# Tile-major attention steps in a decoder kernel: two heads' scores in row tiles, four heads' values in column tiles, and the state rows in two rings of three

## The chip, the core and the metric

The kernel runs on one core of a Trainium2 chip. The metric is the device time of one execution in microseconds (us), from the first to the last instruction, with what little lies around it. Five engines run their own instruction lists in order and wait for each other by semaphores: TensorE (PE, matrix products), VectorE (DVE), ScalarE (ACT), GpSimd (POOL) and SyncE (SP, which only issues transfers).

## The reference, cut to what matters

One decoder layer over four sequences of 512 tokens, width 512: attention with 16 heads of 32, a selective state space mixer whose output is gated by the normed tokens, and a mixture of 16 experts.

```python
# attention, 16 heads of 32, causal
scores = einsum('bhqd,bhkd->bhqk', q, k) / sqrt(HD)
attn = softmax(where(causal, -inf, scores))
out = einsum('bhqk,bhkd->bhqd', attn, v)

# state space: 512 channels, 16 states, 512 tokens in order
dA = exp(d_t * A)
state = state * dA + (d_t * u_t) * B_t     # B_t, C_t: 16 numbers for each token
y_t = (state * C_t).sum(n)

# experts: top 6 of 16, and a shared one
```

## The kernel before, in words

There are two phases. The mixer phase does attention, the state space and the routing for all four sequences (batches); the expert phase, behind it, is not touched.

The mixer phase is one list of steps. A step is (b, g, s): batch b, group g of 0 to 3, and s of 0 to 15; n counts them through, 64 for each batch and 256 in all (`LAST`). Each engine walks the same list in its own loop and does in each step a few pieces of work with an offset of n that is written out by hand, so that the pieces of neighbouring steps overlap across engines. A step has two halves that have nothing to do with each other, and an addition:

- One head and one block of 128 queries of attention. Group g holds four heads; step s is head j and query block t. Before, `j, t = divmod(s, 4)`: all four blocks of a head, then the next head. A block t attends to (t + 1) * 128 keys, so the widths run 128, 256, 384, 512. `scores` (PE) makes one product of 32 rows (the head's width) and adds the causal mask with a second product, into one of two PSUM banks `SC`; `row_max` (DVE) takes the maxima, `softmax` (ACT) the exponentials into `prob`; `transposes` (PE) turns t + 1 blocks into the bank `TB`, `copy_probT` (ACT) copies them to `probT`, and `values` (PE) makes t + 1 products with `vg` into 32 partitions of the bank `OB`.
- One state of the recurrence for 128 channels (the channels of group g, the state s). SP loads the row of B and of C for that state, spread to 128 partitions, into `bcn`; POOL multiplies `dBu = du * B` (`scan_input`), ACT makes the decay into a PSUM bank `DA` (`decay`), DVE runs the recurrence over 512 tokens (`scan`, into `hst`), POOL multiplies by C into `hC` (`c_product`), and PE adds hC, transposed, into the bank `Y` (`sum_states`, four transposes).
- Fills: `fills(b, g, s)` is a table that puts the other PE work of the old, the own and the next batch in chosen steps: projections q, k, v, rotations rq and rk, output `wo`, transposes `ln1`, `ln3`, `gate`, convolution input `ctx`, `norm` and so on. They all go through one PSUM bank `F`, so a fill waits until ACT or DVE has drained the one before.

In a step PE does, in this order: scores(n + 1), transposes(n - 1), values(n - 2), the fill, sum_states(n - 3). At the first sum of a group stands `skip_term`, which waits until ACT has copied `Y` of the group before (`keep_states`, in ACT's step s = 3, behind the copy of `OB` in step 2, `keep_attention`).

Three shapes of PE's array occur, as the profile writes them: 32\*128 for scores (32 rows), 128\*32 for values (32 columns), and 128\*128 for the rest. The matrix data are float32; the mask product is bfloat16. A float32 product is issued as two instructions (two passes), a transpose as one.

Of the kernel before, what the change touches and what calls it, by code (L numbers as in the profile page):

```python
# [42 lines left out]
BR = 4  # L43
RD = 3
RH = 4
# [79 lines left out]
def mixer_phase(nc, sem, bank, cst, x_d, ctx_d, cst_d, par_d, wqkv_d, wo_d, inw_d, xpw_d,  # L125
                dtw_d, gate_d, bc_d, slots0_d, slots_d, xn_d, out_d, counts, slot, entry, s_slot, s_slots):
    with ExitStack() as st:
# [38 lines left out]
        bcn = sb("bcn", [P, BR, 2, S])  # L166
        dBu = sb("dBu", [P, RD, S])
# [5 lines left out]
        prob = sb("prob", [P, 2, S])  # L173
        probT = sb("probT", [P, 2, S])
# [47 lines left out]
        s_bc = [sem(f"s_bc{i}") for i in range(BR)]  # L222
# [57 lines left out]
        with nc.Block() as block:  # L280

            @block.sync
            def _(sp):
# [5 lines left out]
                def load_states(n):  # L289
                    b, g, s = n // (NG * STEPS), n // STEPS % NG, n % STEPS  # L290
                    if g == 0 and s == 0:
                        sp.wait_ge(s_bcst, 16 * b + 16)
                    if n >= BR:
                        sp.wait_ge(s_hC, n - BR + 1)
                        sp.wait_ge(s_dBu, n - BR + 1)
                    src = bc_d[b, :, :].rearrange("(r n) s -> n r s", r=2)[s:s + 1, :, :]
                    sp.dma_start(bcn[:, n % BR, :, :], src.to_broadcast([P, 2, S])).then_inc(s_bc[n % BR], 16)

# [46 lines left out]
            def _(pool):  # L345
# [8 lines left out]
                def scan_input(n):  # L354
                    e = n // STEPS % NG
                    if n % STEPS == 0:
                        pool.wait_ge(s_du, n // STEPS + 1)
                    pool.wait_ge(s_bc[n % BR], 16 * (n // BR) + 16)
                    if n >= RD:
                        pool.wait_ge(s_scan, n - RD + 1)  # L360
                    pool.tensor_tensor(dBu[:, n % RD, :], du[:, e, :], bcn[:, n % BR, 0, :], ALU.mult).then_inc(s_dBu, 1)  # L361

                def c_product(n):
                    pool.wait_ge(s_scan, n + 1)
                    if n >= RH:
                        pool.wait_ge(s_sum, n - RH + 1)
                    pool.tensor_tensor(hC[:, n % RH, :], hst[:, n % RD, :], bcn[:, n % BR, 1, :], ALU.mult).then_inc(s_hC, 1)  # L367

# [33 lines left out]
            def _(act):  # L402
# [25 lines left out]
                def softmax(n):  # L428
                    s = n % STEPS
                    w = (s % NT + 1) * P  # L430
                    act.wait_ge(s_nmx, n + 1)
                    if n >= 2:
                        act.wait_ge(s_tp, n - 1)
                    if s == 0 and n >= 2 * STEPS:
                        act.wait_ge(s_rinv, n // STEPS - 1)
                    act.activation(prob[:, n % 2, 0:w], SC[n % 2][:, 0:w], ACT.Exp, bias=nmx[:, s:s + 1],  # L436
                                   accum_out=rsum[:, n // STEPS % 2, s:s + 1]).then_inc(s_prob, 1)

                def copy_probT(n):
                    w = (n % NT + 1) * P  # L440
                    act.wait_ge(s_tp, n + 1)
                    if n >= 2:
                        act.wait_ge(s_pv, n - 1)
                    act.activation(probT[:, n % 2, 0:w], TB[:, 0:w], ACT.Copy).then_inc(s_pt, 1)

                def keep_attention(i):
                    act.wait_ge(s_pv, (i + 1) * STEPS)
# [54 lines left out]
                for b, g, s in steps():  # L502
# [73 lines left out]
            def _(v):  # L576
# [20 lines left out]
                def row_max(n):  # L597
                    w = (n % NT + 1) * P
# [3 lines left out]
                def scan(n):  # L602
# [4 lines left out]
                    v.tensor_tensor_scan(hst[:, n % RD, :], DA[n % 2][:, :], dBu[:, n % RD, :], 0.0, ALU.mult, ALU.add).then_inc(s_scan, 1)  # L607
# [29 lines left out]
                def reciprocal(i):  # L637
# [6 lines left out]
                    v.tensor_copy(rrep[:, :, :, :], rinv[:, :].rearrange("p (j t) -> p t j", t=NT).unsqueeze(3).to_broadcast(  # L644
# [138 lines left out]
                for b, g, s in steps():  # L783
# [3 lines left out]
                    if 0 <= n < LAST:  # L787
                        row_max(n)
                        scan(n)
# [108 lines left out]
            def _(pe):  # L898
# [3 lines left out]
                def scores(n):  # L902
                    b, g, s = n // (NG * STEPS), n // STEPS % NG, n % STEPS
                    j, t = divmod(s, NT)
                    r = slice(j * HD, (j + 1) * HD)
                    if s == 0:
                        drained(pe, "rk", b, g)
                    if n >= 2:
                        pe.wait_ge(s_prob, n - 1)
                    w = (t + 1) * P  # L910
                    here = qk[r, (b * NG + g) % QR, :, :]
                    pe.matmul(SC[n % 2][:, 0:w], here[:, 0, t * P:w], here[:, 1, 0:w], start=True, stop=False)  # L912
                    pe.matmul(SC[n % 2][:, t * P:w], identb[:, :], maskb[:, :], start=False, stop=True).then_inc(s_sc, 1)

                def transposes(n):
# [3 lines left out]
                    for k in range(n % NT + 1):  # L919
                        ins = pe.transpose(TB[:, k * P:(k + 1) * P], prob[:, n % 2, k * P:(k + 1) * P], ident)  # L920
                    ins.then_inc(s_tp, 1)

                def values(n):
                    i, s = divmod(n, STEPS)
                    j, t = divmod(s, NT)
                    pe.wait_ge(s_pt, n + 1)
                    if s == 0:
# [598 lines left out]
```

## Time and profile before

| | |
|---|---|
| median of 3 runs | 2296.15 us (2293.01 to 2296.62) |
| the profiled execution | 2296.11 us, its span 2294.3 us |
| mixer's 256 steps | 106.7 to 1187.9 us of the span |
| expert phase | about 1255 us to the end |
| PE, POOL, DVE, ACT busy over the span | 93%, 55%, 50%, 40% |
| granted clock of PE, mean over the span | 0.938 of full |

The table's steps were placed by the recurrence: a batch runs from its first scan to the first scan of the next. Busy shares are means over stages of different limits. A PE that is busy is not a PE at its peak: ends of products are modelled, so distances are taken from one start to the next.

### The profile page before, as it was taken

Reading aid. Unit: us, or ns where it says so; the run is one execution under the profiler, and the core shown is the slowest. Engines: PE = TensorE matmul, PEld = TensorE weight load, DVE = VectorE, ACT = ScalarE, POOL = GpSimd, SP = SyncE. Lnnn points to the kernel's source line nnn. Section 1 sums busy time; section 2 is a strip of 40 time slices with the busy share of each in tenths; the row PEclk is TensorE's granted clock in tenths of the full one; section 3 lists DMA queues with packets and bytes.
Section 4 is the critical chain, followed back from the end, with each engine's and each line's share of the span. In section 5 each row is a group of like instructions: output and inputs, shape, how many; then the busy total and the mean of one; then the engine's idle time right before and its main releaser. Section 6 shows DMA issues by size and latency. Waiting matters only on the chain. (4 is left out here: it accounts for less than half of the span.)

```text
span 2294.3 us, 37407 instructions
## 1 busy us (share of the span) xinstructions
PE 2132.3 (93%) x12520; PEld 1593.4 (69%) x12521; DVE 1138.2 (50%) x1905; ACT 920.5 (40%) x2053; POOL 1256.6 (55%) x1177
## 2 busy tenths in 40 slices
PE   4799999999999999999984699999999999999998
PEld 1365555565555655556542589999999999999997
DVE  3255645666467675576543334344443444444442
ACT  1344454554545445445531323233333433343332
POOL 0176666665678766787773465444444444444443
PEclk8999799987999899998876799999999999999999
DMA  3255546364454654545531435455455555445543
GB/s 114 80 164 165 144 126 175 114 180 132 127 173 111 185 142 133 149 109 160 154 97 45 162 61 125 83 112 115 111 115 116 132 132 114 111 113 148 118 83 57
DMA packets 124700, 286.08 MB, mean 125 GB/s; under 512 B 14032, under 2 KB 14160, under 8 KB 121056
## 3 DMA queue, kind: packets, MB, share of 16 engines
q1 hardware_dynamic: 89024, 208.02, 30.5%
q0 software_dynamic: 35568, 76.70, 17.7%
q8 instruction: 57, 0.93, 0.2%
q14 instruction: 51, 0.42, 0.1%
HBM read 238.18 MB, written 47.84 MB: 125 GB/s over the span
## 5 line engine op out<-in xcount | busy, mean ns | idle before, releaser
L361 POOL TENSOR_TENSOR dBu<-du,bcn 128x512 f32<-128x512 f32 x256 | 326.7, 1276 | 228.0 <-DMA bcn<-bc_scratch 201.7
L367 POOL TENSOR_TENSOR hC<-hst,bcn 128x512 f32<-128x512 f32 x256 | 332.6, 1300 | 88.0 <-DVE hst L607 81.6
L607 DVE TENSOR_TENSOR_SCAN hst<-bank,dBu 128x512 f32<-128x512 f32 x256 | 310.9, 1215 | 108.4 <-POOL dBu L361 72.1
L1420 PE MATMUL bank<-xh,w1h 128*128 128x256 f32 (+1 forms) x1728 | 275.6, 281 | 6.1 <-issue 6.1
L1420 PE MATMUL bank<-xl,w1h 128*128 128x256 f32 (+1 forms) x1728 | 276.0, 282 | 0.0
L1420 PE MATMUL bank<-xh,w1l 128*128 128x256 f32 (+1 forms) x1728 | 275.2, 281 | 0.0
L1368 DVE TENSOR_TENSOR a<-bank,silu 128x256 f32<-128x256 f32 (+1 forms) x216 | 91.3, 423 | 361.6 <-ACT silu L1293 361.6
L1235 POOL DMA_INDIRECT out<-y,gone x142 | 228.4, 1609 | 55.3 <-issue 41.2
L1420 PEld LDWEIGHTS bank<-xh,w1h 128*128 128x128 f32 (+1 forms) x1728 | 234.3, 180 | 14.8 <-issue 10.2
L436 ACT ACTIVATE prob<-bank,nmx 128x128 f32<-128x128 f32 (+3 forms) x256 | 133.2, 520 | 276.4 <-DVE nmx L600 265.8
L912 PE MATMUL bank<-qk 32*128 32x128 f32 (+3 forms) x512 | 223.3, 518 | 13.0 <-ACT prob L436 12.9
L1420 PEld LDWEIGHTS bank<-xh,w1l 128*128 128x128 f32 (+1 forms) x1728 | 232.1, 180 | 0.0
L1420 PEld LDWEIGHTS bank<-xl,w1h 128*128 128x128 f32 (+1 forms) x1728 | 231.3, 180 | 0.0
L1214 POOL COPY gone<-gone 128x2 uint32<-128x2 uint32 x71 | 15.1, 213 | 362.1 <-PE bank L1408 238.9
L932 PE MATMUL bank<-probT,vg 128*32 128x128 f32 x1280 | 206.9, 297 | 0.0
L426 ACT ACTIVATE bank<-delta,aneg 128x512 f32<-128x512 f32 x256 | 176.1, 688 | 71.6 <-DVE hst L607 71.5
L1225 POOL DMA_INDIRECT xg<-xn_scratch,gidx x144 | 152.0, 1056 | 86.3 <-POOL gidx L1220 59.7
L1432 PE MATMUL bank<-w2h,ah 128*128 128x512 f32 (+1 forms) x432 | 180.3, 417 | 9.0 <-DVE al L1370 8.7
L1293 ACT ACTIVATE silu<-bank 128x256 f32<-128x256 f32 (+1 forms) x216 | 81.8, 379 | 263.9 <-PE bank L1420 263.8
L952 PEld LDWEIGHTS bank<-cst,hC 128*128 128x128 f32 x1024 | 129.8, 152 | 76.6 <-issue 62.7
L952 PE MATMUL bank<-cst,hC 128*128 128x128 f32 x1024 | 175.0, 298 | 5.2 <-POOL hC L367 5.1
L1432 PE MATMUL bank<-w2h,al 128*128 128x512 f32 (+1 forms) x432 | 172.5, 399 | 0.0
(166 smaller groups left out, 3450.6 us busy)
## 6 DMA issues: line engine op xcount, KB each, us to landing
bcn<-bc_scratch SPq DMA_DIRECT2D x256, 512.0 KB, 4.9
raw<-in_w SPq DMA_DIRECT2D x18, 1408.0 KB
wqkv<-in_wqkv SPq DMA_DIRECT2D x16, 768.0 KB, 7.6
raw<-in_w SPq DMA_DIRECT2D x18, 512.0 KB
xa<-in_x SPq DMA_DIRECT2D x4, 1024.0 KB, 8.5
xb<-in_x SPq DMA_DIRECT2D x4, 1024.0 KB, 8.7
out<-xb SPq DMA_DIRECT2D x4, 1024.0 KB, 7.2
xn_scratch<-ln SPq DMA_DIRECT2D x4, 1024.0 KB, 8.9
```

The costliest lines, as they stand in the source:

```text
L361: pool.tensor_tensor(dBu[:, n % RD, :], du[:, e, :], bcn[:, n % BR, 0, :], ALU.mult).then_inc(s_dBu, 1)
L367: pool.tensor_tensor(hC[:, n % RH, :], hst[:, n % RD, :], bcn[:, n % BR, 1, :], ALU.mult).then_inc(s_hC, 1)
L426: act.activation(DA[n % 2][:, :], delta[:, e, :], ACT.Exp, scale=aneg[:, e, n % STEPS:n % STEPS + 1]).then_inc(s_dA, 1)
L436: act.activation(prob[:, n % 2, 0:w], SC[n % 2][:, 0:w], ACT.Exp, bias=nmx[:, s:s + 1], accum_out=rsum[:, n // STEPS % 2, s:s + 1]).then_i ...
L607: v.tensor_tensor_scan(hst[:, n % RD, :], DA[n % 2][:, :], dBu[:, n % RD, :], 0.0, ALU.mult, ALU.add).then_inc(s_scan, 1)
L912: pe.matmul(SC[n % 2][:, 0:w], here[:, 0, t * P:w], here[:, 1, 0:w], start=True, stop=False)
L932: ins = pe.matmul(OB[j * HD:(j + 1) * HD, t * P:(t + 1) * P], vg[:, i % QR, k, j * HD:(j + 1) * HD], probT[:, n % 2, k * P:(k + 1) * P], s ...
L952: ins = pe.matmul(Y[:, t * P:(t + 1) * P], hC[:, n % RH, t * P:(t + 1) * P], ident, start=False, stop=False, is_transpose=True, skip_group ...
L1225: pool.indirect_dma_start(out=xg[i][:, :], out_offset=None, in_=xn_d[:, :], in_offset=bass.IndirectOffsetOnAxis(ap=gidx[:, i:i + 1], axis= ...
L1235: pool.indirect_dma_start(out=out_d[:, :], out_offset=bass.IndirectOffsetOnAxis(ap=tokens[:, i:i + 1], axis=0), in_=y[i][:, :], in_offset= ...
L1420: ins = pe.matmul(dst, wp[par][:, k, off + o:off + o + m], xp[:, k, :], start=(i == 0), stop=(i == 3 * NK - 1))
L1432: ins = pe.matmul(DOWN[t][:, :], ap[0:m, c, t * P:(t + 1) * P], wp[par][0:m, c, :], start=(c == 0 and j == 0), stop=(c == 2 and j == 2))
```

## The change

Attention in a group now goes block by block: step s is block t = s // 4 and head j = s % 4. Four steps in a row have the same width.

- In every second step PE makes the scores of two heads, in one visit: first the masks of both, then both heads' products, whose 32 rows lie next to each other (`SC[0]` and `SC[1]`). DVE takes two maxima behind the scan (before: one, ahead of it), ACT does two softmaxes behind the copy of `probT`.
- Values of four heads are made together, every fourth step, at the end of the step: for each key block the four heads' products one after another, each in its own 32 columns. `probT` has five buffers (before two), `prob` three.
- transposes(n - 2) stands where transposes(n - 1) stood, and sum_states(n - 2) where sum_states(n - 3) stood.
- The loads of B and C are apart: `bn` and `cn`, three buffers each (before: `bcn`, four of both). SP issues load_b(n + 1) and load_c(n - 1) in step n; 512 transfers of half the size take the place of 256.
- POOL does c_product(n - 1) ahead of scan_input(n + 1); `dBu` has two buffers (before three), `hC` three (before four).

```diff
-BR = 4
+BR = 3
+RU = 2
 RD = 3
-RH = 4
+RH = 3
+RP = 3
+RT = 5
...
+                def load_b(n):
+                    b, s = n // (NG * STEPS), n % STEPS
+                    if n % (NG * STEPS) == 0:
                         sp.wait_ge(s_bcst, 16 * b + 16)
                     if n >= BR:
+                        sp.wait_ge(s_dBu, n - BR + 1)
+                    sp.dma_start(bn[:, n % BR, :], bc_d[b, s:s + 1, :].to_broadcast([P, S])).then_inc(s_bn[n % BR], 16)
+
+                def load_c(n):
+                    b, s = n // (NG * STEPS), n % STEPS
+                    if n >= BR:
...
                 for b, g, s in steps():
                     n = number(b, g, s)
-                    if 0 <= n < LAST:
-                        load_states(n)
+                    if 0 <= n + 1 < LAST:
+                        load_b(n + 1)
+                    if 0 <= n - 1 < LAST:
+                        load_c(n - 1)
...
-                    if n >= RD:
-                        pool.wait_ge(s_scan, n - RD + 1)
-                    pool.tensor_tensor(dBu[:, n % RD, :], du[:, e, :], bcn[:, n % BR, 0, :], ALU.mult).then_inc(s_dBu, 1)
+                    pool.wait_ge(s_bn[n % BR], 16 * (n // BR) + 16)
+                    if n >= RU:
+                        pool.wait_ge(s_scan, n - RU + 1)
+                    pool.tensor_tensor(dBu[:, n % RU, :], du[:, e, :], bn[:, n % BR, :], ALU.mult).then_inc(s_dBu, 1)
...
+                    if 0 <= n - 1 < LAST:
+                        c_product(n - 1)
                     if 0 <= n + 1 < LAST:
                         scan_input(n + 1)
-                    if 0 <= n - 1 < LAST:
-                        c_product(n - 1)
...
-                    if 0 <= n < LAST:
+                    if 0 <= n - 2 < LAST:
+                        copy_probT(n - 2)
+                    if n % 2 == 0 and 0 <= n < LAST:
                         softmax(n)
-                    if 0 <= n - 1 < LAST:
-                        copy_probT(n - 1)
+                        softmax(n + 1)
...
                     if 0 <= n < LAST:
+                        scan(n)
+                    if n % 2 == 0 and 0 <= n < LAST:
                         row_max(n)
-                        scan(n)
+                        row_max(n + 1)
...
+                    t = s // HG
+                    w = (t + 1) * P
+                    if n >= 2:
+                        pe.wait_ge(s_prob, n)
+                    for i in range(2):
+                        pe.matmul(SC[i][:, t * P:w], identb[:, :], maskb[:, :], start=True, stop=False, skip_group_check=True)
                     if s == 0:
                         drained(pe, "rk", b, g)
...
+                    for i in range(2):
+                        j = s % HG + i
+                        here = qk[j * HD:(j + 1) * HD, (b * NG + g) % QR, :, :]
+                        pe.matmul(SC[i][:, 0:w], here[:, 0, t * P:w], here[:, 1, 0:w], start=False, stop=True,
+                                  skip_group_check=True).then_inc(s_sc, 1)
...
                     for k in range(t + 1):
-                        ins = pe.matmul(OB[j * HD:(j + 1) * HD, t * P:(t + 1) * P], vg[:, i % QR, k, j * HD:(j + 1) * HD],
-                                        probT[:, n % 2, k * P:(k + 1) * P], start=(k == 0), stop=(k == t))
+                        for j in range(HG):
+                            ins = pe.matmul(OB[j * HD:(j + 1) * HD, t * P:(t + 1) * P], vg[:, i % QR, k, j * HD:(j + 1) * HD],
+                                            probT[:, (q * HG + j) % RT, k * P:(k + 1) * P], start=(k == 0), stop=(k == t),
+                                            skip_group_check=True)
...
-                    if 0 <= n + 1 < LAST:
-                        scores(n + 1)
-                    if 0 <= n - 1 < LAST:
-                        transposes(n - 1)
+                    if n % 2 == 0 and 0 <= n < LAST:
+                        scores(n)
                     if 0 <= n - 2 < LAST:
-                        values(n - 2)
+                        transposes(n - 2)
                     for name in fills(b, g, s):
                         fill(name)
-                    if 0 <= n - 3 < LAST:
-                        sum_states(n - 3)
+                    if 0 <= n - 2 < LAST:
+                        sum_states(n - 2)
+                    if n % HG == 1 and 0 <= n - HG - 1 < LAST:
+                        values(n // HG - 1)
```

PE before, at the end of a group, in steps that have no fill. L912 are the scores, L913 the mask, L920 the transposes of `prob`, L932 the values, L952 the sums of `hC`; a product of two passes stands as one row entry here.

```order
L912 MATMUL bank<-qk 128x384
L913 MATMUL bank<-maskb,identb 128x128
L920 MATMUL bank<-cst,prob 128x128
L932 MATMUL bank<-probT,vg 32x128 x4
L952 MATMUL bank<-cst,hC 128x128 x4
L912 MATMUL bank<-qk 128x512
L913 MATMUL bank<-maskb,identb 128x128
L920 MATMUL bank<-cst,prob 128x128 x2
L932 MATMUL bank<-probT,vg 32x128
L952 MATMUL bank<-cst,hC 128x128 x4
```

PE now, in the same place. The lines have moved: L930 scores, L924 masks, L938 transposes, L951 values, L972 sums.

```order
L930 MATMUL bank<-qk 128x512 x2
L938 MATMUL bank<-cst,prob 128x128 x4
L972 MATMUL bank<-cst,hC 128x128 x4
L938 MATMUL bank<-cst,prob 128x128 x4
L972 MATMUL bank<-cst,hC 128x128 x4
L924 MATMUL bank<-maskb,identb 128x128 x2
L930 MATMUL bank<-qk 128x128 x2
L938 MATMUL bank<-cst,prob 128x128 x4
L972 MATMUL bank<-cst,hC 128x128 x4
L938 MATMUL bank<-cst,prob 128x128 x4
L972 MATMUL bank<-cst,hC 128x128 x4
L951 MATMUL bank<-probT,vg 32x128 x16
```

Before, each step went from 32 rows to full, to 32 columns and back to full. Now four steps hold two visits to 32 rows and one to 32 columns, and nothing but transposes lies between an even step's last sums and the next odd step's fill.

PE now, at the start of a group (L1007 is the fill `norm`, L962 the skip term that waits for ACT's copy of `Y`):

```order
L951 MATMUL bank<-probT,vg 32x128 x16
L924 MATMUL bank<-maskb,identb 128x128 x2
L930 MATMUL bank<-qk 128x128 x2
L938 MATMUL bank<-cst,prob 128x128
L1007 MATMUL bank<-cst,rrep 128x128 x4
L962 MATMUL bank<-diagD,u 128x128 x4
L972 MATMUL bank<-cst,hC 128x128 x4
```

ACT before at the same place (L450 copies `OB`, L426 is the decay, L436 the softmax, L444 the copy of `probT`, L456 the copy of `Y`):

```order
L450 ACTIVATE ao<-bank 128x512
L426 ACTIVATE bank<-delta,aneg 128x512
L436 ACTIVATE prob,rsum<-bank,nmx 128x384
L444 ACTIVATE probT<-bank 128x256
L456 ACTIVATE yT<-bank 128x4x128
```

ACT now (L462, L438, L456, L448, L468 in the same order of meaning: `OB`, decay, `probT`, softmax, `Y`):

```order
L462 ACTIVATE ao<-bank 128x512
L438 ACTIVATE bank<-delta,aneg 128x512
L456 ACTIVATE probT<-bank 128x128
L448 ACTIVATE prob,rsum<-bank,nmx 128x128 x2
L468 ACTIVATE yT<-bank 128x4x128
```

The skip term has moved on PE from step 3 of a group to step 2, behind `norm`, while ACT's copy of `Y`, for which it waits, is still in its step 3.

## Rows read from the trace of the kernel before

**Rows 1.** Busy time by stretch: the four batches, then groups 2 and 3 of batch 1.

```profile
core 0: us, PE busy (x) PEld busy (x) DVE busy (x) ACT busy (x) POOL busy (x), PEclk, DMA share, GB/s
106.70:362.20 255.50, 243.79 (x1217) 143.72 (x1217) 151.78 (x197) 125.48 (x301) 167.26 (x133) 0.93 0.52 151
362.20:649.00 286.80, 280.57 (x1366) 166.69 (x1366) 180.02 (x287) 136.85 (x327) 178.31 (x141) 0.91 0.51 145
649.00:928.70 279.70, 271.51 (x1367) 161.75 (x1366) 184.48 (x288) 136.56 (x327) 200.36 (x165) 0.95 0.53 150
928.70:1187.90 259.20, 244.34 (x1219) 146.75 (x1219) 158.07 (x243) 123.97 (x304) 195.25 (x161) 0.88 0.52 142
504.70:586.50 81.80, 77.97 (x319) 44.70 (x319) 54.70 (x104) 31.95 (x76) 47.78 (x38) 0.78 0.47 132
586.50:649.00 62.50, 62.50 (x337) 37.50 (x335) 37.16 (x52) 34.80 (x80) 39.29 (x31) 1.00 0.47 130
```

**Rows 2.** Groups by line, 100 to 1150 us: two of PE's lines.

```profile
L932 PE MATMUL bank<-probT,vg 128*32 128x128 f32 x1220 | 194.0, 294 | 0.0
L952 PE MATMUL bank<-cst,hC 128*128 128x128 f32 x972 | 164.0, 295 | 3.0 <-POOL hC L367 2.9
```

**Rows 3.** Timeline of PE, steps without a fill (start us, us, what).

```profile
643.05 0.91 PE L912 MATMUL bank<-qk 32*128 32x384 f32 x2
...
644.17 1.06 PE L932 MATMUL bank<-probT,vg 128*32 128x128 f32 x8
645.16 0.66 PE L952 MATMUL bank<-cst,hC 128*128 128x128 f32 x4
645.75 1.12 PE L912 MATMUL bank<-qk 32*128 32x512 f32 x2
646.80 0.23 PE L913 MATMUL bank<-maskb,identb 128*128 128x128 bf16 x1
646.87 0.39 PE L920 MATMUL bank<-cst,prob 128*128 128x128 f32 x2
647.18 0.41 PE L932 MATMUL bank<-probT,vg 128*32 128x128 f32 x2
647.52 0.66 PE L952 MATMUL bank<-cst,hC 128*128 128x128 f32 x4
648.11 0.48 PE L912 MATMUL bank<-qk 32*128 32x128 f32 x2
648.52 0.23 PE L913 MATMUL bank<-maskb,identb 128*128 128x128 bf16 x1
...
652.75 0.91 PE L912 MATMUL bank<-qk 32*128 32x384 f32 x2
```

**Rows 4.** Groups by line and shape on ACT, 100 to 1150 us.

```profile
L426 ACT ACTIVATE bank<-delta,aneg 128x512 f32<-128x512 f32 x247 | 169.9, 688 | 53.2 <-DVE hst L607 53.0
L436 ACT ACTIVATION_READ_ACCUMULATOR prob<-bank,nmx 128x1 f32 x246 | 48.2, 196 | 0.0
L436 ACT ACTIVATE prob<-bank,nmx 128x128 f32<-128x128 f32 x62 | 22.2, 358 | 69.7 <-DVE nmx L600 59.7 <-PE bank L920 9.9
L444 ACT ACTIVATE probT<-bank 128x128 f32<-128x128 f32 x62 | 16.8, 271 | 15.2 <-PE bank L920 15.2
L456 ACT ACTIVATE yT<-bank 128x512 f32<-128x512 f32 x15 | 9.0, 598 | 23.2 <-PE bank L952 23.2
```

**Rows 5.** The same view on POOL and DVE.

```profile
L367 POOL TENSOR_TENSOR hC<-hst,bcn 128x512 f32<-128x512 f32 x243 | 316.0, 1300 | 88.0 <-DVE hst L607 81.6 <-PE bank L952 6.2
L361 POOL TENSOR_TENSOR dBu<-du,bcn 128x512 f32<-128x512 f32 x245 | 312.5, 1276 | 214.9 <-DMA bcn<-bc_scratch 188.6 <-issue 12.2 <-PE bank L952 7.2
L607 DVE TENSOR_TENSOR_SCAN hst<-bank,dBu 128x512 f32<-128x512 f32 x245 | 297.5, 1214 | 87.8 <-POOL dBu L361 54.8 <-ACT bank L426 18.5 <-issue 14.3
L121 POOL DMA_INDIRECT slots_scratch<-entry,slot x48 | 48.0, 1000 | 7.8 <-issue 6.7
```

**Rows 6.** DMA issues (KB each, median us to landing).

```profile
bcn<-bc_scratch SPq DMA_DIRECT2D x256, 512.0 KB, 4.9
```

More of the change, by code:

```diff
@@ L165, in mixer_phase @@
         t_abs, t_exp, t_w = soft[:, 0, :], soft[:, 1, :], soft[:, 2, :]
-        bcn = sb("bcn", [P, BR, 2, S])
-        dBu = sb("dBu", [P, RD, S])
+        bn = sb("bn", [P, BR, S])
+        cn = sb("cn", [P, BR, S])
+        dBu = sb("dBu", [P, RU, S])
         hst = sb("hst", [P, RD, S])
@@ L172, in mixer_phase @@
         vg = sb("vg", [P, QR, NT, P])
-        prob = sb("prob", [P, 2, S])
-        probT = sb("probT", [P, 2, S])
+        prob = sb("prob", [P, RP, S])
+        probT = sb("probT", [P, RT, S])
         ao = sb("ao", [P, NG, S])
@@ L221, in mixer_phase @@
         s_bcst = sem("s_bcst")
-        s_bc = [sem(f"s_bc{i}") for i in range(BR)]
+        s_bn = [sem(f"s_bn{i}") for i in range(BR)]
+        s_cn = [sem(f"s_cn{i}") for i in range(BR)]
         s_x2st = sem("s_x2st")
@@ L429, in softmax @@
                     s = n % STEPS
-                    w = (s % NT + 1) * P
+                    w = (s // HG + 1) * P
                     act.wait_ge(s_nmx, n + 1)
-                    if n >= 2:
-                        act.wait_ge(s_tp, n - 1)
+                    if n >= RP:
+                        act.wait_ge(s_tp, n - RP + 1)
                     if s == 0 and n >= 2 * STEPS:
                         act.wait_ge(s_rinv, n // STEPS - 1)
-                    act.activation(prob[:, n % 2, 0:w], SC[n % 2][:, 0:w], ACT.Exp, bias=nmx[:, s:s + 1],
+                    act.activation(prob[:, n % RP, 0:w], SC[n % 2][:, 0:w], ACT.Exp, bias=nmx[:, s:s + 1],
                                    accum_out=rsum[:, n // STEPS % 2, s:s + 1]).then_inc(s_prob, 1)
                 def copy_probT(n):
-                    w = (n % NT + 1) * P
+                    w = (n % STEPS // HG + 1) * P
                     act.wait_ge(s_tp, n + 1)
-                    if n >= 2:
-                        act.wait_ge(s_pv, n - 1)
-                    act.activation(probT[:, n % 2, 0:w], TB[:, 0:w], ACT.Copy).then_inc(s_pt, 1)
+                    if n >= RT:
+                        act.wait_ge(s_pv, (n - RT) // HG + 1)
+                    act.activation(probT[:, n % RT, 0:w], TB[:, 0:w], ACT.Copy).then_inc(s_pt, 1)
                 def keep_attention(i):
-                    act.wait_ge(s_pv, (i + 1) * STEPS)
+                    act.wait_ge(s_pv, (i + 1) * NT)
                     if i >= NG:
@@ L597, in row_max @@
                 def row_max(n):
-                    w = (n % NT + 1) * P
+                    w = (n % STEPS // HG + 1) * P
                     v.wait_ge(s_sc, n + 1)
@@ L606, in scan @@
                         v.wait_ge(s_hC, n - RD + 1)
-                    v.tensor_tensor_scan(hst[:, n % RD, :], DA[n % 2][:, :], dBu[:, n % RD, :], 0.0, ALU.mult, ALU.add).then_inc(s_scan, 1)
+                    v.tensor_tensor_scan(hst[:, n % RD, :], DA[n % 2][:, :], dBu[:, n % RU, :], 0.0, ALU.mult, ALU.add).then_inc(s_scan, 1)
                 def row_stats(kind, src, t):
@@ L918, in transposes, with values @@
                         pe.wait_ge(s_pt, n)
-                    for k in range(n % NT + 1):
-                        ins = pe.transpose(TB[:, k * P:(k + 1) * P], prob[:, n % 2, k * P:(k + 1) * P], ident)
+                    for k in range(n % STEPS // HG + 1):
+                        ins = pe.transpose(TB[:, k * P:(k + 1) * P], prob[:, n % RP, k * P:(k + 1) * P], ident)
                     ins.then_inc(s_tp, 1)
[L923 to L927, printed above, removed]
+                def values(q):
+                    i, t = divmod(q, NT)
+                    pe.wait_ge(s_pt, q * HG + HG)
+                    if t == 0:
                         drained(pe, "v", i // NG, i % NG)
@@ L1021, in fill @@
                         if b * NG + i >= QR:
-                            pe.wait_ge(s_pv, (b * NG + i - QR + 1) * STEPS)
+                            pe.wait_ge(s_pv, (b * NG + i - QR + 1) * NT)
                         ins = project(b, i, 2)
```

21 lines of the change are left out of this document (4 added, 17 removed).

## The prediction, made before the changed kernel ran

> **What bounds the kernel now.** I first read the busy time by batch. In each of the four batches PE is busy 94 to 98% of the time, POOL 62 to 75%, DVE and ACT less [rows 1]. Group 3 of batch 1 is the cleanest stretch: PE busy for all of its 62.5 us at the full clock, POOL for 39.3 [rows 1]. Since a busy PE may hide waits, I looked next at the idle time ahead of PE's lines: none ahead of the values and 3.0 us ahead of the sums in 1050 us, while POOL stands idle 214.9 us for B and C rows to land [rows 2, 5]. So in the mixer's 1081 us PE sets the pace nearly everywhere, and the others wait for it or beside it. The clock is the second thing to see: its mean is 0.93, 0.91, 0.95 and 0.88 in the four batches [rows 1]. As it has two levels, 2.4 and 1.2 GHz, the time at the lower is twice the shortfall: 36 + 52 + 28 + 62 = 178 us. There PE does in 178 us what takes 89 at the upper level, so the mixer holds 1081 - 89 = 992 us of work at full clock.
>
> **What a step costs on PE.** Four steps without a fill run from 643.05 to 652.75: 2.43 us each [rows 3]. From start to start within them: eight passes of values take 0.99 us and two take 0.34, so a pass is 0.108 and a visit has 0.12 on top; two transposes take 0.31, that is 2 x 0.108 and 0.10 on top; four sums 0.59, so 0.16 on top; scores of width 512 take 1.05 and of 128 take 0.41, so 128 columns of one pass are 0.107 and the visit has 0.20 on top; the mask is 0.07 [rows 3]. What is on top stands at each place where the array's shape changes: 0.16 and 0.20 into and out of the 32 rows, 0.10 and 0.12 into and out of the 32 columns. That is 0.58 a step.
> The Trainium skill (TensorEngine Tiling, Key Properties) says that a change of tiling mode drains TensorE, but a change of tile within a mode does not, and that tiles work independently. The four surcharges agree with the first half; no row here shows two tiles side by side.
>
> **The change, part by part** (minus is faster).
>
> *Fewer changes of shape.* Four steps had 4 x 0.58 = 2.32 us of surcharges. Now they have two visits to scores (0.36 each) and one to values (0.22), 0.94. That saves 1.38 us, in 64 such fours: **-88 us**. It needs nothing but the new order, and I hold it for the surest term.
>
> *Values in four column tiles.* All values passes are 64 x 20 x 0.108 = 138 us. The products keep their number, but each now follows one in another column tile. No row shows what that gives. One end: all four tiles run together, a quarter is left, -104. The nearest row is the string of passes in one tile, each 0.108 behind the last, which would give 0. The other end: each change of tile costs what a change of shape does, 0.12 for each of 640 products, +77. I take half, **-69**: a product's two passes must follow each other in their own tile, and with issue in order only the second pass of one and the first of the next can lie side by side.
> By the Trainium skill (TensorE: Matmul & The Clock Gate, Measured speedup vs the span model), three column tiles ran 2.38 times as fast; by that figure, as an estimate, 138 us would become 58 and the term -80.
>
> *Scores in two row tiles.* These passes are 64 x 20 x 0.107 = 137 us. In a pair of heads, of four passes one can hide behind its neighbour: **-34**, between 0 and -69 (both heads wholly together), or +26 if the second head pays the 0.20 of a visit, 128 times.
>
> *The clock's share.* Of the 992 us at full clock 89 are done at the lower level, 9%; what is saved there counts twice. On 191 us saved: **-17**.
>
> *Skip term.* It moved ahead by a step on PE, but ACT's copy of the bank Y did not. From the end of the last group's values ACT has to do the copy of OB (as the copy of Y, 0.60), a decay 0.69, a copy of probT 0.27, two softmaxes of 0.36 + 0.20, and the copy of Y 0.60: 3.3 us [rows 4]. PE has in that time two masks, the entry of 0.16, the scores of two heads at width 128 (0.41 + 0.21), one transpose (0.21) and norm's eight passes (0.87): 2.0 us [rows 3]. The wait of 1.3 us at 15 groups' starts is **+19**. All sums and scores behind it on PE wait too; if PE reaches the place late it is 0, if every softmax is late by a scan, some +40.
>
> *Short cover behind a fill.* Fills share one bank. Between two of them PE had sums, scores, mask, transposes and values: 2.43 us on average. From an even to an odd step it now has sums and transposes only: 0.43 + 2.5 x 0.108 = 0.70. The drain is a copy of 0.60 [rows 4] behind two softmaxes. Behind a fill of 3.4 us (eight passes of width 512) the softmaxes are over and nothing waits; for shorter ones they count. Two softmaxes are 1.1 us at the least width and more at the others [rows 4]; with the maxima ahead of them I estimate 2.5 from the scores' end, and the copy makes 3.1. PE comes to the next fill after 0.27 of transposes, the fill and 0.70. With ln1 and ln3 (0.43 us, four in even steps of a batch) it waits 1.7, with rq and rk (1.7 us, eight) 0.4. That is 10 a batch, and as the first and last batch lack some of them, 3.3 batches: **+33**, between 0 and +60.
>
> *Rings and queues.* POOL needs 1.28 + 1.30 = 2.58 us a step [rows 5]. SP issues load_c behind load_b, when dBu of three steps earlier is done, two POOL steps ahead of its use: 5.2 us against a landing of 4.9 for the whole [rows 6]. So the wait for rows mostly goes; it was beside PE, so 0. If two transfers a step landed twice as late, POOL's turn would be (9.8 + 2.6) / 3 = 4.1 us, just the mixer's mean of 4.2. dBu with two buffers and c_product first leaves DVE less slack: between dBu(n) and c_product(n) POOL now has 2.6 us of its own work (before 5.1), and the scan takes 1.2 of it [rows 5]. Maxima that wait for scores now stand ahead of the next scan. All this is hidden while POOL idles a third of the time.
>
> *Floors.* It is not hidden where POOL or DVE come up. In groups 0 and 1 of batches 2 and 3 POOL has 16 x 2.58, twelve slot writes of 1.16, and five other products of 1.3: 62 us [rows 5], against some 55 left to PE. In group 2 DVE alone is busy 54.7 of 81.8 us [rows 1] in pieces that PE waits for in turn. I give back **+20**, bounds 0 and +60.
>
> Sum: -88 - 69 - 34 - 17 + 19 + 33 + 20 = -136. From the profiled execution's 2296.1 us, which is the median of the runs as well, that gives **2160 us**; the expert phase and the ends are unchanged.
>
> **Rivals.**
> *The tiles do not overlap.* The string of passes in one tile [rows 3] is the only thing shown. Then -88 - 8 (clock) + 19 + 33 = -44: 2252 us.
> *They overlap fully.* -88 - 104 - 69 - 24 + 19 + 33 = -233; the floors give back more, I take their +60: 2123 us.
> *A change of tile costs like a change of shape.* 640 x 0.12 and 128 x 0.20 come to +103 on top of -44: 2355 us, slower. It decides at 44 / 768 = 0.06 us for each change. Against it: the two passes of a values product need two weight loads and still follow at 0.108 [rows 3].
> *The clock falls.* Group 2 of batch 1, with most of its steps short of fills, ran at a mean of 0.78, group 3 at 1.00 [rows 1]. A PE with less to do could spend more time at 1.2 GHz. Each further us there costs half; 272 us beyond the 178 would undo the gain and end at 2296. Against it: the fills stay and lie closer together in time. The Trainium skill (TensorE: Matmul & The Clock Gate, HAM oscillation) warns of just this: gaps in PE's work throttle it.
>
> **How the numbers follow.** Half overlap 0.57, at 2160, its own range 2115 to 2210 (skip term, cover and floors between about half of their bounds); full overlap 0.12; none 0.18; dear tiles 0.06; the clock 0.07. From 2100 to 2262 some 8 in 10 lie: most of half and of full overlap, and two thirds of none. A change under 0.2%, 4.6 us, cannot be told from none here. Slower takes the dear tiles and half of the last case, same a little of "none" and the last: faster 0.86, same 0.04, slower 0.10.
>
> **What would show it.** PE's timeline in steps without a fill: four steps near 9.7 - 1.4 - 1.1 - 0.5 = 6.7 us from start to start; values groups of 32 passes in 1.9 us (half), 3.6 (none) or 1.0 (full); pairs of scores at 512 with starts 0.43 apart, one of them near 0. At a group's start a wait of about 1.3 us ahead of the skip term, released by ACT. POOL's wait for rows down from 215 us to a small part. Time at 1.2 GHz near 180 us. The forecast is wrong if values passes stay 0.108 apart, if PE shows idle time of over 100 us, or if the lower clock takes over 250 us.

## The result, and the profile after

The changed kernel took 2255.69 us (median of 4, 2252.52 to 2257.01) against 2296.39 for the kernel before on the same chip: a ratio of 0.9821, 95% interval 0.9804 to 0.9838. It is 41 us faster, outside the uncertainty, inside the predicted range of 2100 to 2262, but less than a third of the 136 us that were forecast. The number is nearest to the rival without overlap (2252), and that rival is not what happened.

First the mixer's steps as one stretch (span, busy PE, PEld, DVE, ACT, POOL, clock, DMA share), placed as the batches of [rows 1] were:

```profile
109.00:1141.60 1032.60, 847.55 (x5146) 535.44 (x5146) 697.29 (x1011) 513.37 (x1256) 744.90 (x599) 0.86 0.48 154
```

It went from 1081 to 1033 us; the rest of the program took 5 us more. PE is busy for 848 us where it was busy for 1040 in the four batches [rows 1], so it now stands idle 185 us, before 41. The mean clock is 0.86: 2 x 0.14 x 1033 = 289 us at 1.2 GHz, before 178.

PE's timeline at the end of a group, as in [rows 3]:

```profile
609.09 0.86 PE L951 MATMUL bank<-probT,vg 128*32 128x128 f32 x24 [1.28 <-ACT probT L456]
609.88 0.28 PE L924 MATMUL bank<-maskb,identb 128*128 128x128 bf16 x2
610.10 1.13 PE L930 MATMUL bank<-qk 32*128 32x512 f32 x4
611.16 0.66 PE L938 MATMUL bank<-cst,prob 128*128 128x128 f32 x4
...
619.56 1.61 PE L951 MATMUL bank<-probT,vg 128*32 128x128 f32 x32
621.11 0.29 PE L924 MATMUL bank<-maskb,identb 128*128 128x128 bf16 x2
```

The tiles run fully side by side. Twenty-four passes of values take 0.79 us from start to start, where 24 x 0.108 and the visit's 0.12 would make 2.71, and a quarter of the passes with the visit 0.77. The scores of two heads at width 512 take 1.06 us, where one head took 1.05 [rows 3]. So TensorE did what the best rival assumed.

But the steps did not get shorter by as much, and here not at all. Four steps without a fill, from the masks at 609.88 to those at 621.11, take 11.23 us; the same place took 9.70 before [rows 3], and the prediction expected 6.7. Below are the two stretches as one row each (columns as above), first now and then before:

```profile
609.88:621.11 11.23, 8.65 (x81) 6.24 (x77) 10.29 (x16) 6.94 (x16) 9.56 (x8) 0.85 0.40 133
643.05:652.75 9.70, 9.70 (x60) 5.85 (x59) 8.00 (x14) 6.23 (x17) 7.23 (x6) 1.00 0.50 149
```

PE was busy without a gap before; now it waits 2.6 us and falls to the lower clock (the 32 passes of values at 619.56 take 1.55 us from start to start). DVE is busy for 10.29 of the 11.23 us and POOL for 9.56. Already before, DVE's 8.00 us in this place were more than the 6.7 that were expected.

What took the gain back are, for the larger part, waits. Idle time ahead of PE's lines, by what ended it (line, tiles, count, busy, mean ns, idle us and releasers), 106 to 1145 us, the longer ones:

```profile
L938 PE MATMUL bank<-cst,prob 128*128 128x128 f32 x638 | 135.5, 316 | 16.3 <-ACT probT L456 16.1
L988 PE MATMUL bank<-lnT,wqkv 128*128 128x512 f32 x224 | 117.2, 672 | 23.0 <-DVE cacc L693 8.3 <-ACT delta L477 8.3 <-ACT qk L487 6.3
L951 PE MATMUL bank<-probT,vg 128*32 128x128 f32 x1248 | 55.6, 314 | 21.9 <-ACT probT L456 21.9
L962 PE MATMUL bank<-diagD,u 128*128 128x128 f32 x128 | 21.3, 319 | 28.0 <-ACT yT L468 28.0
L1021 PE MATMUL bank<-gw,cacc 128*128 128x16 f32 x96 | 20.9, 374 | 18.2 <-ACT cacc L487 18.2
L978 PE MATMUL bank<-cst,ln 128*128 128x128 f32 x96 | 16.2, 295 | 22.0 <-ACT qk L487 12.5 <-ACT vg L494 4.9 <-ACT cacc L487 4.6
```

Most of the releasers are ACT: copies of probT, the copy of Y ahead of the skip term (L962), and drains of the bank that the fills share (L487, L477, L494). Over all of PE's lines in the mixer's steps 106 us of idle time lie ahead of fills (21 before), 36 ahead of transposes and values, for copies of probT (2 before), 28 at the skip term (none before) and 14 ahead of masks, scores and sums (18 before).

The longest wait shows how such a drain gets late. The rows from 736 to 747 us that belong to it, in order of time:

```profile
736.62 1.27 POOL L379 TENSOR_TENSOR hC<-hst,cn 128x512 f32<-128x512 f32 x1
736.65 0.60 PE L978 MATMUL bank<-cst,ln 128*128 128x128 f32 x4
736.66 5.44 DVE L714 TENSOR_TENSOR du<-delta,u 128x512 f32<-128x512 f32 x1
...
737.41 0.47 ACT L456 ACTIVATE probT<-bank 128x384 f32<-128x384 f32 x1
737.86 1.27 POOL L372 TENSOR_TENSOR dBu<-du,bn 128x512 f32<-128x512 f32 x1
...
739.08 1.25 POOL L379 TENSOR_TENSOR hC<-hst,cn 128x512 f32<-128x512 f32 x1
740.30 1.25 POOL L372 TENSOR_TENSOR dBu<-du,bn 128x512 f32<-128x512 f32 x1
...
742.03 0.68 DVE L623 BATCH_NORM_STATS2 stats<-xa 128x6 f32<-128x512 f32 x1
742.64 1.20 DVE L620 TENSOR_TENSOR_SCAN hst<-bank,dBu 128x512 f32<-128x512 f32 x1
743.76 1.25 DVE L613 TENSOR_REDUCE nmx<-bank 128x1 f32<-128x512 f32 x2
...
744.45 0.69 ACT L448 ACTIVATE prob<-bank,nmx 128x512 f32<-128x512 f32 x1 [6.57 <-DVE nmx L613]
...
745.13 0.68 ACT L448 ACTIVATE prob<-bank,nmx 128x512 f32<-128x512 f32 x1
...
745.79 0.59 ACT L487 ACTIVATE cacc<-bank 128x512 f32<-128x512 f32 x1
...
746.52 0.79 PE L1021 MATMUL bank<-gw,cacc 128*128 128x16 f32 x3 [7.59 <-ACT cacc L487]
```

PE finishes its fill (ln3, L978) at 737.25. ACT could drain it from 737.88 on, when its copy of probT (L456) is through, and is idle from there. But in its list two softmaxes stand ahead of the drain; they wait for the maxima, and those stand in DVE's list behind a product of 5.44 us, the statistics of a row and a scan. The drain starts at 745.79 and PE waits 7.59 us. DVE has no gap in this stretch, but this product took 0.68 us at its shortest; over the mixer's steps DVE is busy for 68% and POOL for 72%.

POOL and its rows, as in [rows 5, 6]:

```profile
L379 POOL TENSOR_TENSOR hC<-hst,cn 128x512 f32<-128x512 f32 x256 | 330.4, 1291 | 242.2 <-DVE hst L620 204.8 <-PE bank L972 26.0 <-issue 7.4
L372 POOL TENSOR_TENSOR dBu<-du,bn 128x512 f32<-128x512 f32 x254 | 328.3, 1293 | 0.0
```

The wait for rows of B and C is gone, as expected; POOL waits for the scan in its place, 204.8 us where it was 81.6 [rows 5]. The halved transfers landed in 3.4 and 3.8 us, where the whole took 4.9 [rows 6].

### The profile page after: what moved, and what is told of

Its sections match the earlier page's. It is cut to its first block and busy times, and to the rows that moved or that the text cites. A ratio compares the mean times of both kernels' runs of the same rounds, so it can differ in the third digit from the quotient of the medians.

```text
span 2250.8 us, 37400 instructions
## 1 busy us (share of the span) xinstructions
PE 1940.8 (86%) x12520; PEld 1510.6 (67%) x12521; DVE 1161.1 (52%) x1905; ACT 912.3 (41%) x2053; POOL 1255.7 (56%) x1177
## 5 line engine op out<-in xcount | busy, mean ns | idle before, releaser
L379 POOL TENSOR_TENSOR hC<-hst,cn 128x512 f32<-128x512 f32 x256 | 330.4, 1291 | 242.2 <-DVE hst L620 204.8
L372 POOL TENSOR_TENSOR dBu<-du,bn 128x512 f32<-128x512 f32 x256 | 330.8, 1292 | 6.9 <-DVE du L714 6.9
L456 ACT ACTIVATE probT<-bank 128x128 f32<-128x128 f32 (+3 forms) x256 | 111.2, 434 | 294.2 <-PE bank L938 294.2
L438 ACT ACTIVATE bank<-delta,aneg 128x512 f32<-128x512 f32 x256 | 177.3, 693 | 55.3 <-DVE hst L620 54.9
L972 PEld LDWEIGHTS bank<-cst,hC 128*128 128x128 f32 x1024 | 144.7, 162 | 72.1 <-issue 56.8
L1313 ACT ACTIVATE silu<-bank 128x256 f32<-128x256 f32 (+1 forms) x216 | 81.6, 378 | 262.1 <-PE bank L1440 262.0
L972 PE MATMUL bank<-cst,hC 128*128 128x128 f32 x1024 | 182.0, 308 | 6.3 <-POOL hC L379 6.2
L448 ACT ACTIVATE prob<-bank,nmx 128x128 f32<-128x128 f32 (+3 forms) x256 | 132.3, 524 | 104.7 <-DVE nmx L613 104.5
L1452 PE MATMUL bank<-w2l,ah 128*128 128x512 f32 (+1 forms) x432 | 172.2, 399 | 0.0
```

Of the source, the lines that this page charges most:

```text
L372: pool.tensor_tensor(dBu[:, n % RU, :], du[:, e, :], bn[:, n % BR, :], ALU.mult).then_inc(s_dBu, 1)
L379: pool.tensor_tensor(hC[:, n % RH, :], hst[:, n % RD, :], cn[:, n % BR, :], ALU.mult).then_inc(s_hC, 1)
L438: act.activation(DA[n % 2][:, :], delta[:, e, :], ACT.Exp, scale=aneg[:, e, n % STEPS:n % STEPS + 1]).then_inc(s_dA, 1)
L448: act.activation(prob[:, n % RP, 0:w], SC[n % 2][:, 0:w], ACT.Exp, bias=nmx[:, s:s + 1], accum_out=rsum[:, n // STEPS % 2, s:s + 1]).then_ ...
L456: act.activation(probT[:, n % RT, 0:w], TB[:, 0:w], ACT.Copy).then_inc(s_pt, 1)
L972: ins = pe.matmul(Y[:, t * P:(t + 1) * P], hC[:, n % RH, t * P:(t + 1) * P], ident, start=False, stop=False, is_transpose=True, skip_group ...
```

## The experiments

Ratios are to the kernel before on the same chip, with their 95% intervals; 0.01 is 23 us. The changed kernel is at 0.982.

**Values head by head.** The two loops of the values exchanged.

```diff
-                    for k in range(t + 1):
-                        for j in range(HG):
+                    for j in range(HG):
+                        for k in range(t + 1):
```

> The changed kernel with the values head by head (the two loops exchanged), so that neighbouring products share a column tile. In the changed kernel four column tiles ran together (passes start 6 ns apart), which was worth about 100 us of PE work. Theory hand-offs (the time is set by waits from engine to engine; PE stands idle 184 us of the mixer and has room): most of it hides, +15 to +45 us on 2256. Theory PE sets the pace (the waits are a few places of their own): nearly all of it comes back, +80 to +105 us. Values passes 0.108 us apart in both.

0.9911 (0.9890 to 0.9932), 21 us slower than the changed kernel. Its expectation was wrong in one point: the tiles still overlapped in part.

```profile
615.67 1.59 PE L951 MATMUL bank<-probT,vg 128*32 128x128 f32 x24 [1.28 <-ACT probT L456]
617.19 0.28 PE L924 MATMUL bank<-maskb,identb 128*128 128x128 bf16 x2
```

The same 24 passes take 1.52 us: more than 0.79, far less than 2.71. PE works on the next head before the one in front is through. So the edit added about a third of the work that was meant, and 21 us of time; the mean clock in the mixer's steps rose with it, from 0.86 to 0.89. This does not tell the two theories apart.

**The state half alone.** The kernel before with load_b and load_c, the rings of three, two buffers of dBu and POOL's new order, exactly the lines of the diff for these.

```diff
-BR = 4
+BR = 3
+RU = 2
 RD = 3
-RH = 4
+RH = 3
...
```

> The kernel before with the state half of the change alone: two rings of three, dBu in two buffers, hC in three, c_product ahead of scan_input. Both theories above, with PE at the pace of the kernel before: 2296 within 6 us, POOL's wait for rows of B and C gone. Theory tight ring (the two buffers of dBu and POOL's order hold the recurrence up): slower by 15 to 50 us, with POOL waiting for the scan in place of the rows.

1.0113 (1.0075 to 1.0151), 26 us slower. The state half, which I had priced at nothing, costs time. But the wait was another than the tight ring theory had it (POOL, then PE's scores, which waited 13 us for `prob` before):

```profile
L377 POOL TENSOR_TENSOR hC<-hst,cn 128x512 f32<-128x512 f32 x256 | 330.7, 1292 | 348.5 <-PE bank L962 300.4 <-DVE hst L617 44.9 <-DMA cn<-bc_scratch 2.0
L922 PE MATMUL bank<-qk 32*128 32x256 f32 x510 | 225.1, 523 | 32.6 <-ACT prob L446 32.5
```

POOL waits 300 us for PE's sums (L962): hC has three buffers, and in this kernel the sums still run three steps behind. In the changed kernel they run two behind and that wait is 26.0. So the run shows that the rings bind, but not how much of it is left in the change.

**A looser state loop.** dBu with three buffers and POOL's old order, in the changed kernel (a buffer of probT pays for it).

```diff
-RU = 2
+RU = 3
...
-RT = 5
+RT = 4
...
-                    if 0 <= n - 1 < LAST:
-                        c_product(n - 1)
                     if 0 <= n + 1 < LAST:
                         scan_input(n + 1)
+                    if 0 <= n - 1 < LAST:
+                        c_product(n - 1)
```

> The changed kernel with three buffers for dBu (probT gives one up: four) and POOL's order as before (scan_input ahead of c_product). Theory tight ring: 20 to 40 us faster, since POOL's 205 us of waiting for the scan hold up the next scan. Theory hand-offs of the attention half (PE, DVE, ACT): within 6 us of 2256, POOL only waits elsewhere.

0.9747 (0.9730 to 0.9765), 17 us faster than the changed kernel: the two buffers and the order together do cost, a little under the lower end of what the ring's theory gave. Which of the two it is was not tried. POOL still waits 182.0 us for the scan, before the edit 204.8:

```profile
L379 POOL TENSOR_TENSOR hC<-hst,cn 128x512 f32<-128x512 f32 x256 | 329.3, 1286 | 206.5 <-DVE hst L620 182.0 <-PE bank L972 23.4
```

**ACT's copy of Y early.**

```diff
                     if s == 2 and 1 <= n // STEPS <= NB * NG:
+                        keep_states(n // STEPS - 1)
                         keep_attention(n // STEPS - 1)
-                    if s == 3 and 1 <= n // STEPS <= NB * NG:
-                        keep_states(n // STEPS - 1)
```

> The changed kernel with ACT's copy of the bank Y moved from its step 3 of a group to step 2, ahead of the copy of OB, so that the skip term need not wait for two softmaxes. The wait ahead of the skip term was 28.0 us at 15 places. If it lies on the path that sets the time: 15 to 28 us faster (2228 to 2241). Theory hand-offs, if it is given back in the next wait: 0 to 8 us faster.

0.9812 (0.9794 to 0.9830): no difference that can be measured, at most some 8 us. PE's idle time ahead of the skip term (L961) went from 28.0 to 0.0 and came back in the next waits:

```profile
L961 PE MATMUL bank<-diagD,u 128*128 128x128 f32 x128 | 17.8, 284 | 0.0
L950 PE MATMUL bank<-probT,vg 128*32 128x128 f32 x1280 | 55.6, 308 | 27.0 <-ACT probT L456 27.0
L1070 PE MATMUL bank<-xdbl,dtw 16*128 16x512 f32 x30 | 20.6, 772 | 18.9 <-DVE ao L662 16.5 <-DVE turn L680 2.2
```

The values wait 27.0 us (before the edit 21.9), and the fill behind norm waits 16.5 for DVE, which had been hidden.

**Scores ahead of the odd step's fill.**

```diff
-                    if n % 2 == 0 and 0 <= n < LAST:
-                        scores(n)
                     if 0 <= n - 2 < LAST:
                         transposes(n - 2)
+                    if n % 2 == 1 and 0 <= n + 1 < LAST:
+                        scores(n + 1)
                     for name in fills(b, g, s):
```

> The changed kernel with a pair's scores issued one fill earlier: in the odd step, behind the transposes and ahead of the fill, so that the maxima and softmaxes run beside that fill. Theory hand-offs (PE's fill, then scores, maxima, softmaxes, drain in one line): 15 to 40 us faster, less PE idle ahead of ln1, ln3 and q (L978, L988 and L1021 of the changed kernel, 70 us together). Theory tight ring alone (5 us or less from the attention half): within 6 us of 2256.

0.9812 (0.9785 to 0.9840): again no difference that can be measured. PE's idle time ahead of the fills fell from 106 to 53 us (L988 from 23.0 to 3.0, L1021 from 18.2 to 0.0), but the pair, now earlier, waits for the softmaxes of the pair before (8.0 us in the changed kernel):

```profile
L924 PE MATMUL bank<-maskb,identb 128*128 128x128 bf16 x256 | 38.5, 235 | 85.2 <-ACT prob L448 84.5
```

**Drains ahead of the softmaxes.** On ACT alone: the two softmaxes go to the end of the step, behind the copies that drain the fills' bank.

```diff
                     if 0 <= n - 2 < LAST:
                         copy_probT(n - 2)
-                    if n % 2 == 0 and 0 <= n < LAST:
-                        softmax(n)
-                        softmax(n + 1)
...
                         if s == 11:
                             values(nxt, 1)
+                    if n % 2 == 0 and 0 <= n < LAST:
+                        softmax(n)
+                        softmax(n + 1)
```

> The changed kernel with ACT's drains of the fills ahead of the two softmaxes of a step. If PE's waits for the drain are what holds it (70 us idle ahead of ln1, ln3, q, k and logits): 10 to 30 us faster. If the softmaxes, made later by long fills, then hold the next scores: unchanged within 6 us, or up to 20 us slower.

0.9681 (0.9653 to 0.9709), 32 us faster than the changed kernel, and the largest gain of a single edit. PE's idle time in the mixer's steps went from 185 to 160 us and the clock from 0.86 to 0.88. The waits of the chain shown above are gone or smaller (L1021 before 18.2, L978 before 22.0, L988 before 23.0); the values wait more for their copies, 34.4 us where it was 21.9:

```profile
L988 PE MATMUL bank<-lnT,wqkv 128*128 128x512 f32 x224 | 115.1, 662 | 14.5 <-DVE cacc L693 8.0 <-ACT delta L477 5.8
L978 PE MATMUL bank<-cst,ln 128*128 128x128 f32 x112 | 20.1, 308 | 11.6 <-ACT ln L500 7.6 <-DVE yT L675 2.4 <-ACT qk L487 1.5
L1021 PE MATMUL bank<-gw,cacc 128*128 128x16 f32 x96 | 15.6, 313 | 0.0
```

**More work for PE.** A product of 128 by 512 into the drained bank in each step without a fill, 85 of them; its result is not used.

```diff
+                        filled_so_far = TICKET[name] + 1
+                    if not fills(b, g, s) and 2 <= n < LAST:
+                        pe.wait_ge(s_fdone, filled_so_far)
+                        pe.matmul(F[:, :], ident, qk[:, 0, 0, :], start=True, stop=True)
```

> The changed kernel with one product more, 128 by 512 in float32, 0.86 us at full clock, in each of the steps without a fill (its result is overwritten unread). In the changed kernel PE spent 275 us of the mixer at 1.2 GHz against 174 before. Theory clock (the lower clock costs tens of us): the extra work raises the granted clock and the time falls by 5 to 25 us. Theory hand-offs: PE has room there, so within 8 us, or slower by up to half of the added work.

0.9870 (0.9848 to 0.9892), 12 us slower than the changed kernel.

```profile
109.00:1151.20 1042.20, 871.72 (x5316) 541.60 (x5316) 699.30 (x1011) 514.27 (x1257) 745.62 (x599) 0.91 0.46 152
```

The clock rose from 0.86 to 0.91: 188 us at the lower level instead of 289. The added work is 85 x 0.86 = 73 us at full clock; about 50 us of PE time came back through the clock, so that PE is busy for 24 us more and idle for 170 us where it was 185. The time did not fall, as the clock theory had it. But the added products wait 26 us for the bank themselves, so the run does not separate what the lower clock costs.

**Three edits together** (scores first, copy of Y early, looser loop; the three diffs above).

> The changed kernel with three of the edits together: scores ahead of the odd step's fill, ACT's copy of Y early, dBu in three buffers with POOL's old order. If the three waits lie one behind the other on one path: the sum of the single gains (8, 23 and that of the scores), about 2195 to 2215. If each only hides another: little under the best single one, 2225 to 2233.

0.9633 (0.9608 to 0.9659), 2203 us: 43 us faster than the changed kernel, twice what the three give by themselves (2, 17 and 2). So the waits are not independent: edits that give little alone can give more once another wait is gone.

**The changed kernel again**, as a base on the chip of the next three.

> The changed kernel unaltered, on the same chip as the next three, as their common base: 0.982 of the kernel before, between 0.980 and 0.984.

0.9815 (0.9788 to 0.9843), as first measured. The profiled execution took 2245.38 us, the first one 2252.52. Its mixer's steps:

```profile
109.90:1133.60 1023.70, 838.89 (x5146) 530.63 (x5146) 698.94 (x1012) 513.54 (x1256) 746.20 (x599) 0.87 0.48 155
```

PE is idle for 185 us in both. The stretch is 9 us shorter and PE busy for 9 us less, at a slightly higher clock. This is the same program, so it points to what the lower clock does here: it lengthens PE's busy time, and the waits stay. It is only a pointer, as the chip is another one and the kernel before ran 3 us faster on it, too.

**Drains first, looser loop, copy of Y early** (the diffs above together).

> The changed kernel with ACT's drains ahead of the softmaxes, dBu in three buffers with POOL's old order, and ACT's copy of Y early. Theory of several waits in one line (drain, ring, skip term each hold a stretch of their own): the single gains add, 0.982 - 0.014 - 0.007 - 0.001, about 0.957 to 0.961. Theory of one slow loop through ACT: little under the drain alone, 0.965 to 0.968.

0.9568 (0.9547 to 0.9589), 2195.11 us. It is faster than both kernels, and the gains add: 0.025 together, 0.014, 0.007 and 0.001 apart. So the drains and the state loop are different places, each of which held a stretch of its own; the copy of Y cannot be told from nothing. PE still stands idle for 151 us of the mixer's steps.

**Maxima at the end of DVE's step, too**, in the kernel of the run before.

```diff
-                    if n % 2 == 0 and 0 <= n < LAST:
-                        row_max(n)
-                        row_max(n + 1)
...
                         place(old, s - 12)
+                    if n % 2 == 0 and 0 <= n < LAST:
+                        row_max(n)
+                        row_max(n + 1)
```

> The run before this one (drains first, three buffers of dBu, early copy of Y) with DVE's two maxima moved to the end of its step, behind its drains of the fills, as ACT's softmaxes were. If DVE's maxima hold PE's fills as the softmaxes did: 5 to 20 us faster than that run. If maxima made later hold the next pair of scores: 5 to 40 us slower.

0.9603 (0.9568 to 0.9638): not faster, and not clearly slower.

**Values head by head in the kernel of 2195 us** (the exchange of loops of the first experiment).

> The drains-first, three-buffer, early-copy kernel with the values head by head (no column tiles beside each other). In the changed kernel that cost about 14 us of the 87 us of PE work it adds. With the hand-offs loosened PE should be nearer to setting the pace: 25 to 60 us slower than the same with column tiles together; if the hand-offs still set the time, 5 to 20 us.

0.9611 (0.9585 to 0.9638), 10 us slower than with the tiles together, in the range of the hand-off theory. But the exchange adds less than half of the work that the expectation counted with, and the mean clock rose from 0.88 to 0.90, which gives a part of that back. So the run does not show that PE sets the pace again, and does not rule it out.

## Why the prediction was wrong, by its own steps

- *What bounds the kernel now*: PE's busy time fell by 193 us and the mixer's steps by 49, so PE was the bound, but with the next ones close behind it.
- *Fewer changes of shape* (-88): not measured by itself. The shapes change where the prediction put it, two visits to scores and one to values in four steps.
- *Values in column tiles, scores in row tiles* (-69 and -34): mis-sized. The tiles overlap wholly, which is -104 and -69. The step that failed was the inference "with issue in order only the second pass of one and the first of the next can lie side by side". How much PE work went in all can be worked out from the clock: by its record laid over PE's rows, 174 of the 1040 busy us before and 251 of the 848 now lay at the lower level. At full clock that is 953 us of work before and 722 now, 231 less, where full overlap and the surcharges would make 261 and the prediction had 191.
- *The waits that come in place* (+19, +33, +20): this is the step that missed by most. PE's idle time grew by 144 us, twice the sum of the three terms. *Short cover behind a fill* had the right mechanism and too small a size: the idle time ahead of fills grew by 85 us, where it had 33. It let the maxima and softmaxes start when the scores are done; in the trace they stand behind DVE's other work, and the drain shown above began 8.5 us after its fill had ended. Moving the drains alone gave 32 us back, and PE's waits ahead of fills were by then not gone. The waits for copies of probT, 34 us more than before, stand in no term of the sum. The *skip term* was the best of them (1.3 us forecast; 28.0 over 15, or 1.9) but taking it away gave nothing measurable: it lies beside other waits, not on the path by itself.
- *Rings and queues* (0): wrong. The rows' landing was hidden and the wait for them went, as said. But two buffers of dBu with c_product first cost 17 us. "All this is hidden while POOL idles a third of the time" was the wrong test: that third is a mean over all steps, and in four steps without a fill POOL needs 4 x 2.58 = 10.3 us [rows 5] against the 6.7 that were expected of PE.
- *Floors* (+20): too small, or in too few places. They were put into groups 0 to 2; the four steps shown above, where DVE and POOL are busy for 10.29 and 9.56 of 11.23 us, begin in group 3. What they cost over the whole mixer was not measured.
- *The clock's share* (-17): wrong in sign. The lower level took 289 us and not 178, the rival that I gave 0.07. PE was busy for 77 us more of it than before, which costs 39 us where 17 were to come back. It did not undo the gain.
- *The rivals*: "no overlap" named the time (2252) for the wrong reason, so that its nearness is luck. "Full overlap" named the mechanism and gave 2123; what it put against the gain, waits and floors of +112 together, fell 133 us short, the clock's part included.

The parts make up the whole: -231 of work, +39 of clock and +144 of idle time give -48, and the mixer's steps lost 49 us. The prediction had -191, -17 and +72. Two of its own three signs of being wrong came, the idle time of over 100 us and the lower clock of over 250.

In one line: 193 us less of busy PE came with 144 us more of idle PE, and 49 us are left. Shown by experiment are the drains (32 us), the state loop (17 us), and that these two gains add. What holds the remaining idle time of PE was not settled, and the clock's 39 us are read from the trace, not tested by a run that changes the clock alone.

## What to carry to other kernels

When a kernel is bound by one engine and an edit takes a quarter of that engine's work away, size the next bound by the longest line of hand-offs through the in-order lists, and by each kind of step for itself, not by the other engines' busy shares over the whole, which were 50 to 72% in the changed mixer while PE stood idle for 18%. Put the short copy that another engine waits for ahead of work that waits itself: here that was worth 32 us, beside 41 for the whole change. And before a small ring is called free, follow one buffer round through every engine, with what stands ahead of it in each list.

## What the runs showed of the hardware

- Float32 products in different column or row tiles ran fully side by side: 24 passes in 0.79 us against 0.108 each in one tile. They did so in part even when they were issued head by head (1.52 us): there the passes start in chains, 0.108 apart, of six for a head, and the second chain starts before the fourth pass of the first. So a product in another tile seems to start ahead of earlier ones that wait for their own tile. The Trainium skill (TensorEngine Tiling, Key Properties) says that tiles operate independently; the trace agrees.
- A DVE product with both inputs in SBUF took 5.44 us (L714 above) while POOL ran four products behind each other without a gap. This happened twice; the sixteen such products took 0.68 to 5.44 us, half of them under 1 us. In the kernel before, where POOL waits for rows between its products, they took 0.66 to 3.54. The Trainium skill (SBUF — State Buffer, SBUF: two separate sides) says that the port pair shared by the two is held for a whole instruction and the other waits. The trace agrees that the DVE product ended only behind POOL's run, at 742.10 against 741.55, and here the wait held over four POOL products and not one. So taking POOL's waits away can make DVE later.
